# Second attention of a fused two-layer network: token groups in the outer loop, heads in the inner one, output summed in PSUM

**Trace summary.** How to read it: one execution, slowest core, us unless ns; L and a number is a source line. 1 busy time by engine, 2 the same in 40 slices (tenths; PEclk the granted TensorE clock), 3 DMA queues, 4 the chain that set the end, 5 groups by cost and what they waited for, 6 DMA issues and landing times. The chain is left out here.

```text
span 1308.1 us, 28235 instructions
## 1 busy us (share of the span) xinstructions
PE 1214.0 (93%) x8562; PEld 1115.9 (85%) x8563; DVE 950.8 (73%) x2489; ACT 690.4 (53%) x2069; POOL 497.2 (38%) x476
## 2 busy tenths in 40 slices
PE   4999999999986989999999699999999999999994
PEld 3999999999974769999999588888888888888884
DVE  7456455555557869666666488888888888888888
ACT  4666666666652654444444245554555555555554
POOL 5112211221112447666665133444434444434422
PEclk8899999999988989999999899999999999999998
DMA  7522442244019216555558611111111111111112
GB/s 234 128 43 51 91 87 41 51 89 88 1 33 393 90 55 182 169 169 170 169 170 142 189 41 50 49 50 44 47 45 48 48 48 44 46 37 42 32 32 72
DMA packets 81752, 118.06 MB, mean 90 GB/s; under 512 B 11024, under 2 KB 64912, under 8 KB 81680
## 3 DMA queue, kind: packets, MB, share of 16 engines
q1 hardware_dynamic: 65792, 77.39, 20.9%
q0 software_dynamic: 13824, 37.77, 11.7%
q10 hardware_dynamic: 2064, 2.10, 0.5%
HBM read 81.56 MB, written 35.65 MB: 90 GB/s over the span
## 5 line engine op out<-in xcount | busy, mean ns | idle before, releaser
L1464 POOL DMA_INDIRECT yg<-y_scratch,slots x128 | 133.7, 1044 | 320.3 <-DVE mix L1632 205.9
L1565 ACT ACTIVATE e<-psS,negmax 128x256 f32<-128x256 f32 x256 | 118.3, 474 | 234.7 <-DVE negmax L1641 234.7
L1247 POOL DMA_INDIRECT xg<-xn_scratch,ids x160 | 155.4, 972 | 95.4 <-PE psXr L1259 76.9
L1268 PE MATMUL psGr<-xT,wgu 128*128 128x128 f32 x1280 | 171.5, 277 | 2.3 <-issue 1.9
L1268 PEld LDWEIGHTS psGr<-xT,wgu 128*128 128x128 f32 x1280 | 156.9, 193 | 4.1 <-issue 3.1
L721 POOL TENSOR_TENSOR hlo<-hid,hhi 128x256 fp32r<-128x256 f32 x64 | 47.2, 738 | 267.6 <-ACT hhi L466 267.6
L1641 DVE TENSOR_REDUCE negmax<-psS 128x2 f32<-128x512 f32 x128 | 88.5, 692 | 48.0 <-PE psS L764 46.4
L449 ACT ACTIVATE e<-e,negmax 128x128 f32<-128x128 f32 x128 | 51.3, 401 | 116.8 <-DVE negmax L575 116.3
L1616 DVE SCALAR_TENSOR_TENSOR s<-psO,csum,s 128x256 f32<-128x256 f32 x256 | 106.2, 477 | 2.3
L1600 DVE SCALAR_TENSOR_TENSOR probs<-e,rden,probs_first 128x256 f32<-128x256 f32 x128 | 88.5, 732 | 22.4 <-ACT probs_first L1570 22.2
L1288 ACT ACTIVATE xT<-psXr 128x256 f32<-128x256 f32 x160 | 61.5, 384 | 66.5 <-PE psXr L1259 65.6
(11 more groups left out here) (308 smaller groups left out, 4088.2 us busy)
## 6 DMA issues: line engine op xcount, KB each, us to landing
y_scratch<-y SPq DMA_DIRECT2D x160, 128.0 KB
expert_w<-in_experts SPq DMA_DIRECT2D x4, 3072.0 KB, 27.6
raw_head<-in_heads SPq DMA_DIRECT2D x16, 512.0 KB, 3.3
qst<-qk_scratch SPq DMA_DIRECT2D x42, 128.0 KB, 4.3
kst<-qk_scratch SPq DMA_DIRECT2D x42, 128.0 KB, 4.0
qk_scratch<-qch SPq DMA_DIRECT2D x8, 512.0 KB, 2.8
qk_scratch<-kch SPq DMA_DIRECT2D x8, 512.0 KB, 6.0
xg<-xn_scratch,ids POOLq DMA_INDIRECT x160, 3.0
```

Of the source, the lines that this page charges most:

```text
L1247: pool.indirect_dma_start(xg[:, q], None, routed["xn_dram"], bass.IndirectOffsetOnAxis(ap=ids[:, n:n + 1], axis=0)).then_inc(gathered[q], 16)
L1268: m = pe.matmul(psG[b.k % 2][:, P * j:P * (j + 1)], wgu[:, b.k % 2, 256 * c + P * j:256 * c + P * (j + 1)], xT[:, b.k % 2, c * P:(c + 1) * ...
L1464: pool.indirect_dma_start(yg[:, q], None, routed["y_dram"], bass.IndirectOffsetOnAxis(ap=routed["slots"][:, s.head, 2 * s.g + j:2 * s.g + ...
L1565: m = act.activation(e[:, c], psS[b][:, 256 * i:256 * i + 256], ACT.Exp, bias=negmax[:, c:c + 1], accum_out=den[:, c:c + 1])
```

**Timings so far.**

- time, median of 3 (lowest, highest): 1309.53 us (1308.53, 1310.93)
- the profiled execution: its time, its span: 1309.94 us, 1308.1 us
- busy of the span: PE, DVE, ACT, POOL: 93%, 73%, 53%, 38%
- granted clock over the span: 0.961
- first and last matmul group of the second attention start: 743.04 us, 1284.91 us
- window 800 to 1280 us: PE, DVE, ACT, POOL busy: 462.50, 408.66, 249.26, 194.47 us of 480
- window 100 to 620 us (first layer): PE, DVE, POOL busy: 493.34, 334.52, 180.14 us of 520
- granted clock: 800 to 1280 us, 740 to 760 us: 0.97, 0.84
- in the chain of waits: the column sums of a step: 0.79 us
- in the chain: one 512-column matmul at full clock: 0.23 us
- last step's chain: S multiply-adds end, span ends: 1289.72 us, 1308.1 us

**Reference program.**

```python
def _L1_attn_ref(x, w_qkv, w_o):            # 16 heads of width 128
    qkv = jnp.einsum('bsh,hf->bsf', x, w_qkv)
    ...
    scores = jnp.einsum('bhqd,bhkd->bhqk', q, k) / jnp.sqrt(jnp.float32(D_HEAD))
    probs = jax.nn.softmax(scores, axis=-1)
    values = jnp.einsum('bhqk,bhkd->bhkd', probs, v)   # column sum of probs, times v
    values = values.transpose(0, 2, 1, 3).reshape(b, s, N_HEADS * D_HEAD)
    out = jnp.einsum('bsf,fh->bsh', values, w_o)
    return out
...
x = x + s * g          # s: this attention, g: silu of the routed FFN
```

**Change tried.** The second attention's loops are exchanged: four groups of 512 tokens outside, 16 heads inside. Its step is now queries and keys of this step, values of the last one, scores, column sums of the last one, output of two steps back. The column sums are made as a full matrix by two 512-column matmuls with a matrix of ones, from high and low parts of `probs` (ScalarE, GpSimd); ScalarE copies them from PSUM, VectorE scales the values, and the scaled values are split by ScalarE and GpSimd. The output is summed over heads in PSUM and leaves it once per group, so `s1` and its multiply-adds are gone. All heads' weights are split during the first layer by GpSimd (64 pieces of 512 columns) and stored to DRAM; the second attention loads them, 1 MB each, into a ring of four, once for each of its 64 steps; three of the ring are filled during the experts. SiLU of the routed FFN, the product and the sum with `x2` run per group, the first three inside the following group's steps. The diff, cut to its core:

```diff
+        def load_head(a, par):
+            done = 4 * a.n + 2 * par - 2
+            sp.wait_ge(head_split, done if isinstance(done, int) else sp.snap(done))
+            sp.sem_inc(wait_done, 1)
+            sp.dma_start(head_raw[:, par], args["heads"][2 * a.n + par]).then_inc(head_in[par], 16)
...
+            if a is not None and h == 9:
+                load_head(a, 0)
...
+        def store_head(b, par):
+            act.wait_ge(head_split, 4 * b.n + 2 * par + 2)
+            act.sem_inc(wait_done, 1)
+            act.dma_start(heads_dram[2 * b.n + par], head[:].bitcast(F32)).then_inc(head_stored, 16)
...
+            if b is not None and h % 8 < 4:
+                split_head(b, h // 8, h % 8)
...
+        def split_head(b, par, piece):
+
+            i = 2 * b.n + par
+            cols = slice(512 * (piece % 2), 512 * (piece % 2) + 512)
+            if piece == 0:
+                pool.wait_ge(head_in[par], 16 * b.n + 16)
+                pool.sem_inc(wait_done, 1)
+                wait(pool, head_stored, 16 * i)
+            if piece == 2:
+                pool.wait_ge(head_split, 2 * i + 1)
+            pool.sem_inc(wait_done, 1)
+            if piece < 2:
+                m = pool.tensor_copy(head[:, 0, cols], head_raw[:, par, cols])
+            else:
+                m = pool.tensor_tensor(head[:, 1, cols], head_raw[:, par, cols], head[:, 0, cols].bitcast(F32), ALU.subtract)
+            if piece % 2:
+                m.then_inc(head_split, 1)
...
+            if isinstance(s.n, int) and 20 <= s.n < 23:
+                sp.dma_start(wr[s.n - 20][:].bitcast(F32), heads_dram[s.n - 20]).then_inc(t["ring_in"][s.n - 20], 16)
...
+        for s in range(NS):
+            if s >= 3:
+                wait(sp, o_ok, s - 3)
+                sp.dma_start(wr[s % RING1][:].bitcast(F32), heads_dram[s % NH]).then_inc(ring_in[s % RING1], 16)
...
+        def v_lo(s):
+            pool.wait_ge(vhi_ok, s + 1)
+            wait(pool, o_ok, s)
+            pool.tensor_tensor(vlo[:], vc[:], vhi[:].bitcast(F32), ALU.subtract).then_inc(vlo_ok, 1)
+
+        def probs_low(s):
+            pool.wait_ge(probs_hi_ok, s + 1)
+            wait(pool, c_ok, s)
+            pool.tensor_tensor(plo[:], probs[:].rearrange("p b k -> p (b k)"), phi[:].bitcast(F32), ALU.subtract).then_inc(probs_lo_ok, 1)
+
+        def add_x2(g, b):
+            pool.wait_ge(prod_ok, 2 * g + b + 1)
+            pool.wait_ge(x2_in, 16 * (g + 1))
+            pool.tensor_tensor(both(f, g, b), both(f, g, b), x2g[:, 2 * b:2 * b + 2].rearrange("p t d -> p (t d)"), ALU.add).then_inc(sum_ok, 1)
+
+        gather(0)
+        gather(1)
+        for s in range(NS + 2):
+            if s >= 2:
+                v_lo(s - 2)
+            if s + 1 < NS:
+                gather(2 * s + 2)
+            if 1 <= s <= NS:
+                probs_low(s - 1)
+            if s + 1 < NS:
+                gather(2 * s + 3)
+            if s % NH == 3 and NH < s < NS:
+                add_x2(s // NH - 1, 0)
+                add_x2(s // NH - 1, 1)
+        add_x2(NG - 1, 0)
...
-        def column_sums(s):
-
-            pe.wait_ge(probs_ok, s.n + 1)
-            wait(pe, csum_ok, s.n)
-            for c in range(4):
-                last = mm(psC[:, c:c + 1], probs[:, c // 2, P * (c % 2):P * (c % 2 + 1)], one[:], start=True, stop=True)
-            last.then_inc(c_ok, 1)
...
+        def column_sums(s):
+            pe.wait_ge(probs_hi_ok, s + 1)
+            wait(pe, c_copied, s)
+            mm(psC[:], ones_r[:], phi[:], start=True, stop=False)
+            pe.wait_ge(probs_lo_ok, s + 1)
+            mm(psC[:], ones_r[:], plo[:], start=False, stop=True).then_inc(c_ok, 1)
...
+        def out_proj(s):
+            g, head = s // NH, s % NH
+            if head == 0:
+                wait(pe, prod_ok, 2 * g)
+            pe.wait_ge(vlo_ok, s + 1)
+            w = wr[s % RING1]
+            for i in range(4):
+                tok = slice(P * i, P * i + P)
+                last = split3(mm, psO[i // 2][:, 256 * (i % 2):256 * (i % 2) + 256], vhi[:, tok], vlo[:, tok], w[:, 0, 768:1024], w[:, 1, 768:1024],
+                              head == 0 and i % 2 == 0, head == NH - 1, True)
+            last.then_inc(o_ok, 1)
+
+        for s in range(NS + 2):
+            if s < NS:
+                pe.wait_ge(ring_in[s % RING1], 16 * (s // RING1 + 1))
+                for j in range(2):
+                    wait(pe, plo_ok[j], s)
+                    proj(s, j, psQK[j], p_ok[j])
+            if 1 <= s <= NS:
+                values(s - 1)
+            if s < NS:
+                scores(s)
+            if 1 <= s <= NS:
+                column_sums(s - 1)
+            if s >= 2:
+                out_proj(s - 2)
...
+        def exps(s, b):
+            act.wait_ge(max_ok, 2 * s + b + 1)
+            wait(act, probs_ok, s)
+            for i in range(2):
+                c = 2 * b + i
+                m = act.activation(e[:, c], psS[b][:, 256 * i:256 * i + 256], ACT.Exp, bias=negmax[:, c:c + 1], accum_out=den[:, c:c + 1])
+            m.then_inc(exp_ok, 1)
...
+        def copy_c(s):
+            act.wait_ge(c_ok, s + 1)
+            wait(act, vc_ok, s)
+            act.activation(c_sb[:], psC[:], ACT.Copy).then_inc(c_copied, 1)
+
+        def v_hi(s):
+            act.wait_ge(vc_ok, s + 1)
+            wait(act, o_ok, s)
+            act.activation(vhi[:], vc[:], ACT.Copy).then_inc(vhi_ok, 1)
...
+        def tanh_of(g):
+            act.wait_ge(mixed, 32 * g + 32)
+            wait(act, silu_ok, g)
+            for b in range(2):
+                m = act.activation(th[:, 2 * b:2 * b + 2].rearrange("p t d -> p (t d)"), both(f, g, b), ACT.Tanh, scale=0.5)
+            m.then_inc(tanh_ok, 1)
+
+        for s in range(NS + 2):
+            if s >= 2:
+                v_hi(s - 2)
+            if 1 <= s <= NS:
+                scale_first(s - 1)
+            if s < NS:
+                qk_hi(s, 0)
+            if 1 <= s <= NS:
+                probs_high(s - 1)
+            if s < NS:
+                qk_hi(s, 1)
+            if s % NH == 0 and s > 0:
+                tanh_of(s // NH - 1)
+            if s < NS:
+                exps(s, 0)
+            if 1 <= s <= NS:
+                copy_c(s - 1)
+            if s < NS:
+                exps(s, 1)
...
+        def add_probs(s, b):
+            dve.wait_ge(first_ok, s + 1)
+            wait(dve, probs_lo_ok, s)
+            m = dve.scalar_tensor_tensor(probs[:, b], e[:, 2 * b + 1], rden[:, 2 * b + 1:2 * b + 2], first[:, b], ALU.mult, ALU.add)
+            if b:
+                m.then_inc(probs_ok, 1)
+
+        def scale_values(s):
+            dve.wait_ge(v_ok, s + 1)
+            dve.wait_ge(c_copied, s + 1)
+            wait(dve, vlo_ok, s)
+            dve.tensor_tensor(vc[:], psV[:], c_sb[:], ALU.mult).then_inc(vc_ok, 1)
...
-        def accumulate(s):
-
-            dve.wait_ge(c_ok, s.n + 1)
-            dve.wait_ge(acc_ok, s.n + 1)
-            dve.tensor_copy(csum[:], psC[:, 0:4]).then_inc(csum_ok, 1)
-            dve.wait_ge(csum_ok, s.n + 1)
-            dve.wait_ge(o_ok, s.n + 1)
-            for i in range(4):
-                dst = s1[:, 4 * s.g + i]
-                m = dve.scalar_tensor_tensor(dst, psO[i // 2][:, 256 * (i % 2):256 * (i % 2) + 256], csum[:, i:i + 1], dst, ALU.mult, ALU.add)
-            m.then_inc(acc_ok, 1)
...
+        def product(g):
+            dve.wait_ge(silu_ok, g + 1)
+            dve.wait_ge(o_ok, NH * (g + 1))
+                dve.scalar_tensor_tensor(both(f, g, b), psO[b][:], 0.5, both(f, g, b), ALU.mult, ALU.mult).then_inc(prod_ok, 1)
+
+        for s in range(NS + 1):
+            if s >= 1:
+                reciprocals(s - 1)
+            if s < NS:
+                proj_lo(s, 0)
+            if s >= 1:
+                add_probs(s - 1, 0)
+                add_probs(s - 1, 1)
+            if s < NS:
+                proj_lo(s, 1)
+                mix_in(2 * s)
+            if s % NH == 2 and s > NH:
+                product(s // NH - 1)
+            if s < NS:
+                row_max(s, 0)
+                mix_in(2 * s + 1)
+                row_max(s, 1)
+            if s >= 1:
+                scale_values(s - 1)
+            if s % NH == 0 and s > 0:
+                silu(s // NH - 1)
...
```

More of the change, by code:

```diff
@@ L119, in layer0 @@
     wait_done = t["wait_done"]
-    raw = sb("raw_qkvo", [P, 4, 2, 256])
-    fold = [sb("fold0", [P, 8, 256]), raw_dn]
+    with ExitStack() as only_at_first:
+        raw = only_at_first.enter_context(nc.sbuf_tensor("raw_qkvo", [P, 4, 2, 256], F32))
+        fold = [only_at_first.enter_context(nc.sbuf_tensor("fold0", [P, 8, 256], F32)), raw_dn]
+    head_raw = sb("head_raw", [P, 2, 1024])
+    head = sb("head_hi_lo", [P, 2, 1024], F32R)
+    head_in = [sem("head_in0"), sem("head_in1")]
+    head_split, head_stored = sem("head_split"), sem("head_stored")
     had = sb("had", [P, P])
@@ L234, in step @@
                 restack(a)
+            if a is not None and h == 9:
```

(221 more changed lines are left out.)

66 lines of the change are left out of this document (18 added, 48 removed).

**Estimate beforehand.** The prediction took a serial loop over ScalarE, VectorE and half of the scores, 9.6 us a step, to bound the second attention. It summed 1309.5 + 68 + 19 - 13 + 5 to about 1388 us, range 1325 to 1435 us.

**Effect.** Slower: a run takes 5.2% more time than it did.

The changed kernel takes 1378.38 us (median of 4 runs, 1375.7 to 1382.91), the kernel before 1310.23 us beside it (median of 4). The ratio is 1.0521, with a 95% interval of 1.0485 to 1.0558: about 68 us slower. The profiled execution's span is 1373.9 us, against 1308.1.

What follows compares the result with a forecast made beforehand.

Steps and rivals of the forecast that it cites:

- TensorE stops being the bound and waits for the low keys: Second attention: TensorE's work falls to about 7.5 us a step; only 1.4 us of values' projection stands behind the keys.
- The loop over ScalarE, VectorE and half of the scores is 9.6 us long: Second attention: exponentials, probabilities, queries, keys, half of the scores and first maximum form a serial loop of 9.6 us a step.
- 64 steps cost 68 us more: Second attention: 64 steps at 9.6 instead of 8.53 us add about 68 us.
- Half a chance of a lower clock, 19 us: Second attention's scores: idle time may lower the clock, up to 0.6 us more per step; half counted, 19 us.
- Early weights and a shorter tail give back 13 us: Around the second attention: weights loaded early and a shorter tail save about 13 us.
- GpSimd's splits cost 5 us in the first layer: First layer: GpSimd's weight splits contend with VectorE and cost about 5 us.
- VectorE is held by GpSimd: Second attention before: GpSimd's weight split holds the probabilities 3.06 instead of 0.88 us, one step in four; the change removes it.
- The other side, TensorE staying the bound at about 1240 us: Second attention: ScalarE and VectorE overlap more, TensorE bounds at 7.5 us a step, about 1240 us; faster was given 0.12.

**Why the prediction of a slowdown was right, point by point.**

The main cause: the new order of work ties ScalarE, VectorE and half of the scores into one serial loop of 9.42 us a step, while TensorE has work for about 7.6 us. Before, a calm step was 7.87 us, and 8.54 us in the mean of 63 steps. With only the order changed on two engines (the probabilities ahead of the low queries, the high keys ahead of the high probabilities) the kernel took 1295.66 us instead of 1378.38, with a ratio to the kernel before of 0.9898 (0.9874 to 0.9922). So the order made it slower, and the rest of the change taken together (exchanged loops, ring of weights, full matrix of column sums) did not; what each of these parts costs or gives alone, no run shows.

**TensorE stops being the bound and waits for the low keys.** Right. In 800 to 1280 us it was busy 393 us instead of 462 and waited 1.67 us for the low keys in a calm step. When four of its 44 matmuls in a step were taken away, the undisturbed steps stayed at 9.43 us: its work is not what sets the step.

**The loop over ScalarE, VectorE and half of the scores is 9.6 us long.** Right in its links and within 2% in its length: 9.42 us in the trace. The terms as listed add up to 9.68 us before any hand-over, so 9.6 is itself rounded down. The difference lies in ScalarE's block of exponentials, copy of the sums and split of the values: it was put at 2.57 + 0.58 = 3.15 us and takes 1050.07 - 1047.22 = 2.85 us; the other links take 6.57 us against 6.53. The waits showed each link: VectorE 1.64 us for the high queries, ScalarE 1.54 us for the probabilities, VectorE 1.18 us for the high keys, ScalarE 2.52 us for the maximum. Putting the probabilities ahead of the low queries cut the step to 8.69 us and the time to 1332.42 us.

**64 steps cost 68 us more.** 65.2 us in the trace, but by two errors that nearly cancel, and that is luck. The calm step is 0.18 us shorter than was summed, 11 us in all. The changes of group were put at nothing: from the maximum at 1055.91 to the fourth after it at 1096.29 us it is 40.38 us, 2.7 us more than four calm steps. The third change costs the same and the first 3.8 us, so about 9 us in all. In each, SiLU's product on VectorE ahead of the reciprocals adds 0.8 us, the product with the output ahead of the maximum 0.5 us, and the step in which GpSimd adds `x2` is 1.5 us longer (10.93 us, from one start of the high queries to the next). The first has slow scores in one more step.

**Half a chance of a lower clock, 19 us.** This term was far too large: the granted clock was 0.99 in 800 to 1280 us, and the scores ran at 0.12 us a matmul in 59 of 64 steps. In the other five they ran at 0.19 to 0.21 us, with a granted clock of 0.50 to 0.61 over the first 2 us, each time behind a wait of over 2 us. Three of the five stand in steps that GpSimd's sum lengthens anyway: with four matmuls a step fewer, such a step took 10.9 us with the scores at either pace. The other two are 0.9 and 1.1 us longer than their like, so the clock cost about 2 us, an estimate from these steps. With 0.47 us less work on TensorE in each step, the wait of a calm step grew to 2.12 us, all or part of the scores ran slow in 18 steps, the mean clock of the whole run fell from 0.972 to 0.945, and the time rose to 1396.07 us.

**Early weights and a shorter tail give back 13 us.** Only the first half came. The gap from the last expert matmul to the first query shrank from 9.3 to 3.5 us, 5.8 us; before, that query waited 8.68 us for VectorE's split of the first head's weights. The tail did not shrink: from the last step's queries to the end it is 27.0 us against 26.8. The combination of all tiles is gone from it, but the last output now hangs on a longer chain: probabilities, two parts of them, sums, copy, scaling, two parts, output, product.

**GpSimd's splits cost 5 us in the first layer.** Wrong for the first layer, which was 0.5 us longer. That the last expert matmul came 6.2 us later, near the forecast 5, is luck: nearly all of it came in the experts and from something else, where VectorE's copies waited 6.0 us for buffers whose stores share a queue with three 1 MB loads; the first wait ahead of a copy is at 525 us, right behind those loads. From 520 to 530 us the DMA engines were also busy for a share of 0.96 instead of 0.58. No run took the loads away, so for this part the trace alone speaks, and whether the order in the queue or the busy DMA engines held the stores stays open.

**VectorE is held by GpSimd.** The trace before shows it: beside a split of weights on GpSimd the probabilities took 3.06 us instead of 0.88 us. In the changed kernel they took 0.87 us in calm steps. But the change brought a new case that the prediction left out: once in each change of group GpSimd's sum with `x2` (2.53 us) stands beside VectorE's mixing of expert outputs, which then takes 1.81 to 2.15 instead of 0.48 us, in the step that is 1.5 us longer. That is some 4.5 of the 65 us, read from the trace. And the probabilities were held again as soon as they stood ahead of the low queries: they then met GpSimd's subtraction of 1.30 us and took 1.22 us. The Trainium skill's page "SBUF — State Buffer", section "Who interferes with whom", says that a VectorE instruction with two inputs in SBUF contends with a GpSimd instruction that reads SBUF. By that rule the trace agrees, with 1.22 us against 0.87: the probabilities have both inputs in SBUF.

**The other side, TensorE staying the bound at about 1240 us,** did not come. Even with both orders exchanged, the step was 8.03 us and the time 1295.66 us.

The weight traffic, which rose from 44 to 144 GB/s, was no cause either: with the loads of 60 steps left out the kernel took 1378.09 us.

**What to carry to other kernels.**

In a software pipeline, draw the loop that the fixed orders of two engines close, not only each engine's sum: here no engine was busier than 82% of its stretch and the step was 24% longer than TensorE's work. Follow an item from the engine's last result back to itself through every in-order neighbour; a link that stands in the loop only because it is ahead in its engine's queue (the low queries ahead of the probabilities) costs its full length in each step and can be taken out by an exchange of two lines. Look also at what a prefetch of whole megabytes does to a queue of small stores whose buffers are needed back: here the experts took 5.6 us longer with three such loads in it, though no run tried them elsewhere.

**What the runs showed of the hardware that was not expected.**

Less work made the kernel slower. Taking four matmuls from each step, 0.47 us of TensorE's time off the critical loop, raised the time from 1378.38 to 1396.07 us: the wait ahead of the scores went from 1.67 to 2.12 us, and in 18 of 64 steps the scores came out of it with their matmuls up to 0.21 instead of 0.12 us apart; in one such step the granted clock was 0.50 for 2 us, that is 1.2 instead of 2.4 GHz. The kernel with all its matmuls shows the same on a smaller scale: its five steps with slow scores all stand behind waits of 2.11 to 3.09 us, and none of its waits of 1.67 us was followed by slow scores. Not every wait above 2 us was, in either kernel. In a kernel whose TensorE waits in each step, a saving on TensorE alone can cost time.
